# Masked keys shared by VectorE and ScalarE, and GpSimd's low halves of weights held until VectorE's copies are made

**Profiler page.** One profiled execution on the slowest core, in us unless ns is written; L12 is line 12 of the kernel. 1 busy time (PEld: TensorE's weight loads), 2 busy tenths in 40 slices (PEclk: granted clock), 3 DMA queues, 4 the chain that ended last, 5 costly groups with the idle time before them and its releaser, 6 DMA issues.

```text
span 285.2 us, 11030 instructions
## 1 busy us (share of the span) xinstructions
PE 235.1 (82%) x4285; PEld 186.6 (65%) x4287; DVE 192.9 (68%) x477; ACT 137.0 (48%) x286; POOL 94.0 (33%) x102
## 2 busy tenths in 40 slices
PE   0684667987798989898869886769999999999992
PEld 0452634866576777666657654268889898988881
DVE  6879699749588887879776665626655556555540
ACT  1047444748759586868777623014333333334330
POOL 4735210605160707070607431211334322222112
PEclk9997596899999999999999995579999999999999
DMA  4799100000321231314150221021112221111000
GB/s 142 252 341 417 70 0 2 3 5 20 133 88 66 51 138 34 159 23 170 16 210 5 73 69 58 21 78 44 54 52 60 72 76 55 54 54 50 17 11 0
DMA packets 7724, 23.13 MB, mean 81 GB/s; under 512 B 1861, under 2 KB 2247, under 8 KB 6529
## 3 DMA queue, kind: packets, MB, share of 16 engines
q1 hardware_dynamic: 5504, 16.63, 16.5%
q0 software_dynamic: 2176, 5.85, 7.1%
HBM read 18.42 MB, written 4.42 MB: 80 GB/s over the span
## 4 chain that ended last, share of the span: by engine, by line
PE 49%; DVE 27%; ACT 8%; issue 6%; DMA 5%; POOL 1%; SPq 1%; POOLq 0%; DVEq 0%
DVE mx_b L843 9%; PE banks L1527 6%; PE banks L1513 6%; PE banks L1347 5%; PE banks L1515 5%; DVE x L873 4%; PE banks L1514 4%; PE banks L1529 4%; PE banks L1528 4%; ACT probs L598 3%; PE banks L1226 3%; ACT kz L571 2%; PE banks L1200 2%; DMA shared<-w_patch 2%; DVE rot L836 2%
## 5 line engine op out<-in xcount | busy, mean ns | idle before, releaser
L683 ACT ACTIVATE junk<-banks,col 128x120 f32<-128x120 f32 x112 | 31.3, 362 | 70.5 <-PE banks L1515 69.3
L1513 PE MATMUL banks<-probs,wh 128*128 128x120 f16 x224 | 45.4, 220 | 1.2 <-DVE probs L1093 1.2
L1515 PE MATMUL banks<-probs,wl 128*128 128x120 f16 x224 | 45.2, 219 | 0.0
L1514 PE MATMUL banks<-probs,wh 128*128 128x120 f16 x224 | 45.2, 219 | 0.0
L469 POOL TENSOR_TENSOR wl<-shared,wh 128x1024 f16<-128x1024 f32 x16 | 33.9, 2134 | 18.4 <-ACT wh L624 18.4
L843 DVE TENSOR_REDUCE mx_b<-banks 128x8 f32<-128x512 f32 (+2 forms) x24 | 26.8, 1144 | 12.0 <-PE banks L1226 11.9
L499 POOL DMA_INDIRECT shared<-tokrows,from_rows x14 | 14.4, 1028 | 60.1 <-DVE shared L1100 49.1
L1527 PE MATMUL banks<-wh,probs 128*120 x112 | 32.7, 292 | 0.5 <-DVE probs L1109 0.3
L1529 PE MATMUL banks<-wl,probs 128*120 x112 | 30.5, 272 | 0.0
L1528 PE MATMUL banks<-wh,probs 128*120 x112 | 30.5, 272 | 0.0
L1513 PEld LDWEIGHTS banks<-probs,wh 128*128 x224 | 22.1, 99 | 5.2 <-issue 1.9
(11 more groups left out here) (191 smaller groups left out, 585.0 us busy)
## 6 DMA issues: line engine op xcount, KB each, us to landing
shared<-w_exp SPq DMA_DIRECT2D x8, 1024.0 KB, 5.2
tokrows<-rows SPq DMA_DIRECT2D x8, 256.0 KB, 4.6
rb<-rows_b SPq DMA_DIRECT2D x1, 1154.0 KB, 10.1
shared<-w_small SPq DMA_DIRECT2D x2, 512.0 KB, 6.5
shared<-patches SPq DMA_DIRECT2D x3, 296.0 KB, 4.2
shared<-w_patch SPq DMA_DIRECT2D x3, 256.0 KB, 5.2
rb<-rows_b SPq DMA_DIRECT2D x2, 256.0 KB, 4.2
tokrows<-rows SPq DMA_DIRECT2D x8, 64.0 KB
```

Source lines behind the costliest of these rows:

```text
L683: act.activation(gf[:, n, :], hidden[par][n // 4][:, (n % 4) * TS:(n % 4 + 1) * TS], ACT.Gelu, bias=col[:, bass.ds(e * KF + (6 + n), 1)], ...
L1513: mm(o, wh[k][:, bass.ds(at, P)], xs[par][:, 0, k, :], start=k == 0, stop=False)
L1514: mm(o, wh[k][:, bass.ds(at, P)], xs[par][:, 1, k, :], start=False, stop=False)
L1515: last = mm(o, wl[k][:, bass.ds(at, P)], xs[par][:, 0, k, :], start=False, stop=k == K2 - 1)
```

**Old kernel.**

| | before |
|---|---|
| median of 3 runs | 288.33 us (286.35 to 288.41) |
| the profiled execution's own time | 287.16 us |
| its span in the profile | 285.2 us |
| TensorE matmul busy | 235.1 us (82%) |
| VectorE busy | 192.9 us (68%) |
| ScalarE busy | 137.0 us (48%) |
| GpSimd busy | 94.0 us (33%) |
| GpSimd's `w_low`, 16 subtractions | 33.9 us, 2134 ns each |

**Task.**

```python
Q = _apply_rope(proj(Wq, bq), cos, sin)
K = _apply_rope(proj(Wk, bk), cos, sin)
scores = jnp.einsum('bhqd,bhkd->bhqk', Q, K) * (1.0 / jnp.sqrt(jnp.asarray(hs, x.dtype)))
scores = jnp.where(causal, scores, -1e10)
att = jax.nn.softmax(scores, axis=-1)
y = jnp.einsum('bhqk,bhkd->bhqd', att, V)
...
h = jnp.einsum('bld,edf->belf', x, W1) + b1[None, :, None, :]
h = jax.nn.gelu(h, approximate=False)
y = jnp.einsum('belf,efd->beld', h, W2) + b2[None, :, None, :]
```

**Change tried.** VectorE makes the first two of the four masked copies, straight after the rotation, and ScalarE the last two; for sequence 0 VectorE makes all four as before. VectorE's copies count on a semaphore of their own, and TensorE waits for both. GpSimd's `w_low` for half 0 no longer stands ahead of the loop: in batch t, half 2t is made first, after a wait for VectorE's copies of sequence t + 2, and half 2t + 1 last, after the image columns and the standard deviations (before: halves 2t + 1 and 2t + 2, both last).

```diff
--- before.py
+++ after.py
@@ -284,7 +284,9 @@
         vps = steps("vps", "v")
         rope = steps("rope", "qe qo ke ko rot")
         v_ok = steps("v_ok", "v1 v2")
-        kz_ok = steps("kz_ok", "h0 h1 h2 h3")
+        KEYS_DVE = 2
+        kz_ok = steps("kz_ok", " ".join(f"h{j}" for j in range(KEYS_DVE, GRP)))
+        kz_dve = sem("kz_dve")
         mps = steps("mps", "a b")
         mrow = steps("mrow", "t")
         mx = steps("mx", "a0 a1 b w")
@@ -469,8 +471,10 @@
                 pool.tensor_tensor(wl[k][:, n * HN:(n + 1) * HN], wst[n % 2][:, k * HN:(k + 1) * HN],
                                    wh[k][:, n * HN:(n + 1) * HN], ALU.subtract).then_inc(wlo.sem, 1)
 
-            w_low(*w_halves[0])
             for t in range(B):
+                if t + 2 < B:
+                    pool.wait_ge(kz_dve, GRP + KEYS_DVE * (t + 2))
+                w_low(*w_halves[2 * t])
                 if t >= 1:
                     image_columns(t - 1)
                 if t == 7:
@@ -479,8 +483,7 @@
                     inverse_std(t - 1, 0)
                 if t == 7:
                     inverse_std(1, 1)
-                for half in w_of[t]:
-                    w_low(*half)
+                w_low(*w_halves[2 * t + 1])
             image_columns(7)
             inverse_std(7, 0)
             inverse_std(2, 1)
@@ -567,7 +570,7 @@
                 act.wait_ge(rope.sem, rope.at(b))
                 if b >= 3:
                     act.wait_ge(sps.sem, sps.at(b - 3))
-                for j in range(GRP):
+                for j in range(2, GRP):
                     act.activation(kz[b % 3][:, j, :], rot[b % 3][:, 1, :], ACT.Identity, bias=zero[:, :],
                                    scale=headmask[:, j:j + 1]).then_inc(kz_ok.sem, 1)
 
@@ -836,6 +839,15 @@
                     v.tensor_tensor(rot[b % 3][:, :, :], rot_a[:, :, :], rot_b[:, :, :], ALU.subtract)\
                      .then_inc(rope.sem, 1)
 
+            def keys_by_head(b, n=2):
+
+                dve.wait_ge(rope.sem, rope.at(b))
+                if b >= 3:
+                    dve.wait_ge(sps.sem, sps.at(b - 3))
+                for j in range(n):
+                    v.tensor_scalar(kz[b % 3][:, j, :], rot[b % 3][:, 1, :], headmask[:, j:j + 1], None, ALU.mult)\
+                     .then_inc(kz_dve, 1)
+
             def scores_of(n, heads, at=0):
                 return banks[:, S0:S0 + GRP, at:at + heads * n].rearrange("p r (e n) -> p r e n", e=heads)
 
@@ -941,6 +953,7 @@
                 if t + 2 < B:
                     rotate(t + 2, 0)
                     rotate(t + 2, 1)
+                    keys_by_head(t + 2)
                 if t >= 1:
                     normalise(t - 1, 1)
                 if t + 1 < B:
@@ -971,21 +984,16 @@
                 if t == 6:
                     image(0)
 
-            def first_keys():
-                dve.wait_ge(rope.sem, rope.at(0))
-                for j in range(GRP):
-                    v.tensor_scalar(kz[0][:, j, :], rot[0][:, 1, :], headmask[:, j:j + 1], None, ALU.mult)\
-                     .then_inc(kz_ok.sem, 1)
-
             dve.wait_ge(ld_cb, 16)
             v.tensor_copy(sel[:, :, :], selcol.unsqueeze(2).to_broadcast([P, GRP, P])).then_inc(sel_ok, 1)
             dve.wait_ge(wsplit_a, 3)
             dve.wait_ge(ld_c, 16)
             rotate(0, 0)
             rotate(0, 1)
-            first_keys()
+            keys_by_head(0, GRP)
             rotate(1, 0)
             rotate(1, 1)
+            keys_by_head(1)
             maxima(0)
             weigh_pair(1, 0)
             maxima_last(0)
@@ -1246,7 +1254,9 @@
 
             def maxima(b):
 
-                pe.wait_ge(kz_ok.sem, kz_ok.at(b))
+                pe.wait_ge(kz_dve, GRP + KEYS_DVE * b)
+                if b >= 1:
+                    pe.wait_ge(kz_ok.sem, kz_ok.at(b - 1))
                 for r in range(GRP):
                     if b >= 2:
                         pe.wait_ge(ex.sem, ex.at(b - 2, f"a{r // 2}"))
```

**Effect.** Faster: a run takes 0.85% less time than it did.

| | before | after |
|---|---|---|
| median | 287.38 us (6 runs, 286.35 to 288.41) | 284.80 us (6 runs, 284.24 to 286.64) |
| ratio to before, 95% interval | 1 | 0.9915 (0.9885 to 0.9944) |
| the profiled execution's own time, its span | 287.16, 285.2 us | 286.03, 284.1 us |
| VectorE, ScalarE busy | 192.9, 137.0 us | 193.6, 131.0 us |

The kernel is about 0.85% faster, 2.4 us. Measured a second time the same kernel came out at 0.9958 (0.9930 to 0.9985), 1.2 us. The first profiled execution is one of the change's slower ones: TensorE's granted clock was 0.925 of full speed over its whole span, against 0.943 to 0.944 in the three fastest.

The account below looks back on a forecast made before the run. The bound was taken to be the steady batches' loop through VectorE, ScalarE and TensorE, with ScalarE's copies on the chain. Gains of 1.6 us (copies) and 0.6 us (low halves), about 2.2 us, gave 286.0 us, between 283.7 and 288.6 us.

Parts of the forecast that it names:

- The net of the copies, 0.27 us a batch: Steady batch: two copies leave ScalarE's chain (0.83 or 1.02 us), VectorE's two cost 0.60 us; net gain about 0.27 us.
- Times six batches, 1.6 us: Steady loop: the copies' net gain of about 0.27 us counts in each of six batches, 1.6 us in all.
- The low halves, 0.6 us once: First batch: if GpSimd's work beside it slows the rotation's last step (1.12 against 0.50 us), 0.6 us return once.
- That the halves then fall where VectorE has slack: GpSimd's low halves, moved behind the copies, were to run where VectorE has its slack; no separate size given.
- The way to a slower kernel: GpSimd's half slows VectorE's normalising, or its copies take 0.51 us: near 289.5 or 292 us; over 1% slower, chance 0.10.

**Why the prediction was right on the time, and where its steps missed.**

The prediction was 286.0 us, by a gain of about 2.2 us on the 288.33 us then known of before, and most likely within 1%. Measured were 284.8 us against 287.38 us, a ratio of 0.9915 or 2.4 us, and 0.9958 or 1.2 us the second time. The sum of 2.2 us agrees by luck: one of its two terms was 1.0 us too large (1.6 us for 0.60 in the traces), the other 1.0 us too small (0.6 us for 1.60), and the two errors cancel.

**The cause, in two parts.** The larger part is GpSimd's low halves, its subtractions for the weights' low fp16 part, 2.13 us each. A half at work held up VectorE instructions that read two SBUF operands until it ended: mx_w, the small product behind the row maxima (mx_b), took 0.44 to 0.51 us in the steady batches and 0.26 us once the halves had moved, and the rotation's last step in the first batch 1.12 us and then 0.50. With the low halves moved alone, and all four copies left on ScalarE, the kernel took 0.9911 and, measured again, 0.9925 of the time of before, and its trace showed 1.60 us less from the rotation of sequence 1 to the maxima of sequence 7. The smaller part is the masked copies: with two of four moved to VectorE and the low halves left as before, the ratio was 0.9955, and the same stretch was 0.60 us shorter.

**The net of the copies, 0.27 us a batch: right.** The prediction set 0.60 us more on VectorE against 0.83 us less on ScalarE; that is 0.23 us, 1.4 us in six batches, a little under the 0.27 and 1.6 us that it went on with. The trace shows 0.55 against 0.84 us, and with only the copies moved the steady batch went from 14.58 to 14.30 us.

**Times six batches, 1.6 us: mis-sized.** The loop, from the maxima of sequence 2 to those of sequence 7, has five such batches, and it shortened by 1.26 us with only the copies moved. The sixth pair of copies, sequence 2's, lies where VectorE waits 5.2 us for TensorE anyway and changes nothing. The prediction also left out sequence 1's two copies: they come between VectorE's rotation and its first maxima, ahead of the loop, with nothing to win for them. The stretch ahead of the loop, from the rotation of sequence 1 to the maxima of sequence 2, was 0.66 us longer with only the copies moved. In the change with these two copies put back on ScalarE, VectorE's first maxima started 0.50 us after the start of the rotation's last step in place of 1.06, and stretch and loop together fell by 0.53 us. So the copies' term is 0.60 us in the traces, not 1.6.

**The low halves, 0.6 us once: the mechanism right, the size too small.** The prediction had 0.6 us come back in the first batch if GpSimd at work was why the rotation's last step took 1.12 us there. It did fall to 0.50 us, with the low halves moved alone too, so GpSimd was the cause. The prediction did not see that mx_w paid the same toll in every steady batch: its 0.44 us passes for its own length until it is set beside the end of GpSimd's instruction, 0.12 us earlier. Four steady batches at 0.18 to 0.25 us, 0.9 us together, belong to this term, which came to 1.60 us. More was left: in the first batch mx_w took 1.60 us before and after, held up by the half that still runs first.

**That the halves then fall where VectorE has slack: in small part, but at no price.** The moved half of a steady batch runs from 101.73 to 103.85 us. Until 103.12 that is beside VectorE's normalising, which is on the chain; VectorE is idle only for the half's last 0.44 us. Nothing there was held up: the reciprocal took 1.18 us and the product behind it 0.33, with 1.19 and 0.33 before. The way to a slower kernel, copies of 0.51 us or a slower normalising, did not come: the copies took 0.30 us. (Its half microsecond in each of six batches, less the whole 2.2 us, would have ended at 289.1 us from 288.33, not at 289.5.)

**What bounds it now.** ScalarE's copies and exponentials no longer end last; TensorE's output product of the text rows does, which waits for the low part of yT, written by VectorE. With a third copy on VectorE the batch grew by 0.11 us, to 14.16, and the ratio was 0.9940.

**What stays open.** That the copies are worth 0.60 us and the low halves 1.60 rests on single traces. The times are coarser: they don't tell the change (0.9915 and 0.9958) from the low halves moved alone (0.9911 and 0.9925), nor, the second time, from the copies moved alone (0.9955). By the ratios the parts are larger than in their traces, 1.3 us (0.7 to 1.9) for the copies and 2.6 us (1.8 to 3.4) or 2.2 us (1.4 to 2.9) for the low halves, and add up to more than the change; why is not shown. With sequence 1's two copies back on ScalarE the kernel measured 284.75 us, 1.8 us below the change beside it, of which the traces' stretches account for 0.53 us. The spans of the two profiled executions differ by 2.1 us: 0.95 us of it lies ahead of sequence 1's rotation and 0.62 us behind the maxima of sequence 7, where the edit changes no copy. How much of this is TensorE's clock, which was lower in the change's executions there, no run shows.

**What to carry to other kernels.**

Set the end of each VectorE instruction with two SBUF operands beside the end of GpSimd's instructions. Where they coincide, and the instruction is shorter elsewhere (here mx_w, 0.26 us for 0.44 to 1.60), the duration holds a wait that no idle time shows; here moving GpSimd's instruction by a few microseconds took it away. When work moves from one engine of a loop to another, count each instance by where it falls: five of the seven pairs of copies that moved to VectorE paid (1.26 us together), one was free, and the one ahead of the loop took half of the gain back (0.66 us). A gain on a loop ends where the next path stands: here two copies off ScalarE shortened the batch, and the third made it 0.11 us longer.

**What the runs showed of the hardware.**

The masked copies can be held up too, although each reads only one SBUF tensor besides its mask column. In the change with sequence 1's copies put back on ScalarE, VectorE started the four copies of sequence 0 at 35.67, while GpSimd was in a subtraction of the small weights; the view of the copies' line (ns min/median/max) and GpSimd's timeline:

```profile
L848 DVE TENSOR_SCALAR kz<-rot,cf x16: 290/300/1081, 35.7 to 127.7; 128x165 f32<-128x165 f32 x16
```

```profile
35.31 1.33 POOL L438 TENSOR_TENSOR wsl<-shared,wsh 128x512 f16<-128x512 f32 x1 [3.37 <-ACT wsh L553]
```

One copy took 1,081 ns, and if it was the first of the four it ended about where GpSimd did, 36.64 us (35.67 + 1.08 = 36.75). A wait such as the change gives GpSimd keeps the two apart; in the steady batches they don't meet without it either, as the copies kept 0.30 us with only the copies moved. The section "Who interferes with whom" of the Trainium skill's page "SBUF — State Buffer" names tensor_scalar among the operations that can take the pair of ports shared with GpSimd; this row agrees.

The order of the two starts goes with which of them is longer. In that execution the rotation's last step for sequence 0 started 0.17 us ahead of the same subtraction and kept its 0.50 us, and GpSimd took 1.33 us. In the kernel before, it started 0.18 us behind and took 1.33 us, and GpSimd 1.15. The kernel before, then that execution:

```profile
35.41 1.33 DVE L836 TENSOR_TENSOR rot<-rot_a,rot_b 128x330 f32<-128x330 f32 x1
...
35.23 1.15 POOL L436 TENSOR_TENSOR wsl<-shared,wsh 128x512 f16<-128x512 f32 x1 [3.37 <-ACT wsh L550]
```

```profile
35.14 0.50 DVE L839 TENSOR_TENSOR rot<-rot_a,rot_b 128x330 f32<-128x330 f32 x1
```

TensorE's granted clock ahead of the loop differed between executions of one kernel. The windows view (PE, PEld, DVE, ACT and POOL busy with counts, granted clock, DMA share, GB/s), the change's first and second trace:

```profile
20.00:40.00 20.00, 11.66 (x118) 9.34 (x116) 16.99 (x55) 9.54 (x19) 7.21 (x9) 0.66 0.51 208
40.00:60.00 20.00, 15.97 (x292) 11.35 (x290) 14.66 (x32) 11.25 (x21) 4.71 (x5) 0.74 0.01 2
```

```profile
20.00:40.00 20.00, 11.32 (x119) 8.90 (x118) 17.02 (x54) 9.39 (x18) 7.22 (x9) 0.74 0.52 211
40.00:60.00 20.00, 15.56 (x299) 11.24 (x300) 14.96 (x33) 11.87 (x22) 4.71 (x5) 0.83 0.01 2
```

These are means over stretches with both levels, 1.2 and 2.4 GHz. With 0.66 and 0.74 the same kernel took 97.41 us from the rotation of sequence 1 to the maxima of sequence 7, with 0.74 and 0.83 it took 96.66 us: 0.75 us, more than the copies are worth. Over whole executions, the change's three with a clock of 0.943 or 0.944 took 284.24 to 284.65 us and its three with 0.920 to 0.931 took 284.95 to 286.64 us; in the twelve executions with only the copies moved no such order is seen. Two traces of kernels that differ by so little are to be compared by stretches, and at the same clock.
